# One transformer layer on one core: the first batch's biases, late query projection and late query copies in another order

## The chip, the cores and the metric

The kernel runs on one core of one Trainium2 chip. The metric is the device time of one execution, in microseconds (us); the median of several executions is compared.

## The reference

`x` has the shape 4 x 1024 x 128 (batches, tokens, width), all in float32. The layer is pre-norm attention followed by a routed expert layer, each with a residual:

```python
qkv = layernorm(x) @ qkv_w.T + qkv_b            # 16 heads of 8, per batch
q, k = rotary(q), rotary(k)
attn = softmax(q @ k.T * 8 ** -0.5)             # 1024 x 1024 for each of 64 heads
x = x + (attn @ v) @ proj_w.T + proj_b
z = layernorm(x)
chosen = argmax(z @ gate_w.T)                   # 8 experts
x = x + z + (z @ expert_w[chosen].T)
```

## The kernel before, in words

**Units and turns.** The 64 heads are taken in 16 quads of 4, each quad in two halves of 512 queries. A half is 16 turns, so the main loop has 512 turns (`UNITS`), and a tail of some turns behind it. Every engine walks the same loop `for t in range(END)`; what it does in which turn is written out by hand in constants at the head of the file (T_..., Q_..., `turn_of`). There is no planner: an engine does its list in order and waits on semaphores.

In a turn TensorE makes two "max" tiles (L1055: 128 queries x 512 keys, into one of three single banks `ps_m`), which VectorE reduces to row maxima (L940). From turn `LAG` = 24 on it also makes two "score" tiles of the half that lies 24 turns back (L1140, into one of two double banks `ps_s`), of which ScalarE takes the exponential (L811), and from turn 28 on, every second turn, it multiplies these by the values (L1175). The score matmul carries three more rows than the max matmul: the negated maxima in three bf16 parts. They come from the 16 turns of a half: VectorE's last reduction (L946), four small operations on POOL, a transpose on TensorE in turn `T_ROWS` = 19 of the first half (L1089), a copy on ScalarE into `ms_t` (L768), and a DMA from SP in the next turn into rows of `q_st` (L387, two pieces of 6 KB). TensorE waits for that DMA (`s_mrow`, L1136) at the first score tile of the half.

**Stacks.** For the max and score matmuls q and k are split in three bf16 parts each, and the parts are stacked on partitions in `q_st` and `k_st` by 36 DMAs from SP per batch (L342, L344): 12 for the first half of the queries, 12 for all keys, 12 for the second half of the queries. Quad 0 alone does not use the DMAs: its stacks are picked out by matmuls with 0/1 matrices (`picked`, L1018), copied by VectorE (`first_k`, L860) and ScalarE (`first_q`, L717).

**The first batch's start.** Before the loop, the order on TensorE is: transposes of the weights, four matmuls of two columns each that bring the q and k biases into the permuted order (L988; the bias columns `b_cols` come by a DMA of 1 KB, L356), the rotary tables' first halves (L994), the transposes of the normalised tokens (L970), the projections of the first 512 tokens for k and q (L1005), the late (second 512 tokens) projection of k, the tables' second halves (L994), the late projection of q (L1005 by L1032), the picks of quad 0 (L1018), and then turn 0. The weights wait at L981 counts two DMAs on one semaphore, `w_nat` (192 KB) and `b_cols`. ScalarE copies the biases at L689 and the late projections with bias at L711. POOL multiplies the late halves by the rotary tables (L507, L509) and makes the residues and low parts (L511, L513), while ScalarE makes high and middle parts in turns 3 and 4 for k, 9 and 11 for q (L745, L748). The late k is picked for quad 0 in turn 6, the late q in turn 13. SP's list for batch 0 is two stack copies a turn from turn 0: the first q half, the keys (behind a wait for the low part of the late k), the late q half (behind the low part of the late q, L450 to L452), and all of these stand in its program ahead of the rows DMA of turn 20. All 36 count on one semaphore, and TensorE waits for all of them at turn 32, the start of quad 1 (L1046).

**Rings.** `score_ring` and `max_ring` list in which order the banks are filled; a fill waits until the one two (or three) places earlier has been read.

Of the kernel before, what the change touches and what calls it, by code (L numbers as in the profile page):

```python
# [4 lines left out]
P = 128  # L5
B, N, D = 4, 1024, 128
# [40 lines left out]
T_LATE_HIGH, T_LATE_MIDDLE = (3, 9), (4, 11)  # L47
T_FIRST_K1, T_FIRST_Q1 = 6, 13
T_PV = LAG + 4
T_OUT = LAG + 19  # L50
# [44 lines left out]
def score_ring():  # L95

    yield "weights",
    for n in range(2):
        yield "table", n, 0
    yield "xt", 0, 0  # L100
    yield "xt", 0, 1
    yield "late qk", 1
    for n in range(2):
        yield "table", n, 1
    yield "late qk", 0
    for a in range(2):
        yield "first q", 0, a
    for t in range(END):
        if t == T_FIRST_Q1:
            for a in range(2):  # L110
                yield "first q", 1, a
        for n in range(4):
            if t == T_VALUES0[n]:
                yield "v", 0, n
        for n in range(2):
            if t == T_EXPERTS0[n]:
                yield "expert weights", n
        if t == T_TAIL0:
# [71 lines left out]
def layer_kernel(nc, x, qkv_w, qkv_b, proj_w, proj_b, gate_w, expert_w, ident_rot_c, cos_c, sin_c, rank_c, mine_c, out, parts, max_rows, heads_t, rden_t):  # L190
# [4 lines left out]
    with ctx:  # L195
# [92 lines left out]

        s_x, s_wqkv, s_tables, s_vb, s_rows, s_wtail = sem("x_loaded"), sem("qkv_w_loaded"), sem("tables_loaded"), sem("v_bias_loaded"), sem("tail_rows_loaded"), sem("tail_w_loaded")
        s_ident, s_idbf, s_ones, s_onesl, s_vones = sem("ident_loaded"), sem("ident_bf_made"), sem("ones_made"), sem("ones_placed"), sem("v_ring_ones")  # L290
# [6 lines left out]
        s_prod, s_rope, s_hi, s_res, s_mid, s_lo = sem("rotary_products"), sem("rope_made"), sem("high_part"), sem("first_residue"), sem("middle_part"), sem("low_part")  # L297
        s_stack = [sem("stack_loaded_even"), sem("stack_loaded_odd")]
        s_turned = [sem("q_turned"), sem("k_turned")]
# [38 lines left out]
        def load_stack(eng, b, n):  # L338
            qk, half, j, r = LOAD_ORDER[n] if b else FIRST_ORDER[n]
            heads, rows = slice(j * ROW_TILE, (j + 1) * ROW_TILE), slice(j * ROW_TILE + r * HD, j * ROW_TILE + (r + 1) * HD)  # L340
            if qk:
                eng.dma_start(k_st[rows, b % 2, :, :], split_sb[heads, 1, K_PARTS[r], :]).then_inc(s_stack[b % 2], 16)  # L342
            else:
                eng.dma_start(q_st[rows, b % 2, half, :, :], split_sb[heads, 0, Q_PARTS[r], half * HALF:(half + 1) * HALF]).then_inc(s_stack[b % 2], 16)  # L344

# [6 lines left out]
        def _(sp):  # L352
            load_x0(sp, 0)
            sp.dma_start(w_nat[:, :, :], qkv_w.rearrange("(c p) d -> p c d", p=P)).then_inc(s_wqkv, 16)
            load_x0(sp, 1)
            sp.dma_start(b_cols[:, :], qkv_b[0:2 * D].rearrange("(c p) -> p c", p=P), allow_slow_non_contiguous=True).then_inc(s_wqkv, 16)  # L356
            sp.wait_ge(s_wqkv, 32)
            sp.wait_ge(s_x0[0], 32)
# [15 lines left out]
            for t in range(END):  # L374
# [70 lines left out]
                for b in range(B):  # L445
                    for at in [t - turn_of("stack", b)] if b else [2 * t, 2 * t + 1]:
                        if not 0 <= at < LOADS:
                            continue
                        if b == 0 and at in (EACH, 2 * EACH):
                            sp.wait_ge(s_hi1, at // EACH)  # L450
                            sp.wait_ge(s_mid1, at // EACH)
                            sp.wait_ge(s_lo1, at // EACH)  # L452
                        if b and at == 0:
                            sp.wait_ge(s_lo, 4 * b)
                            sp.wait_ge(s_sfree, S_AT["scores", (b - 1) * BATCH_TURNS - 1 if b > 1 else QUAD_TURNS - 1] + 1)
                        load_stack(sp, b, at)
# [5 lines left out]
        def _(pool):  # L462
# [40 lines left out]
            for n, qk in enumerate((1, 0)):  # L503
                cols = slice(HALF, N)
                pool.wait_ge(s_sfree, S_AT["late qk", qk] + 1)
                for a, table in ((0, cos_t), (1, sin_t)):
# [29 lines left out]
            def split(b, n):  # L536
# [3 lines left out]
                if n == 0:  # L540
                    pool.wait_ge(s_stack[(b - 1) % 2], 16 * LOADS * ((b - 1) // 2 + 1))
                rope, res = rc[:, qk, 0, :], rc[:, qk, 1, :]
# [120 lines left out]
        def _(act):  # L663
# [23 lines left out]
            src = filled_with("weights")  # L687
            nc.scalar.activation(w_t[:, :, :].rearrange("p c d -> p (c d)"), src[:, 0:5 * P], ACT.Copy)
            nc.scalar.activation(b_qk[:, :, :].rearrange("p a b -> p (a b)"), src[:, 5 * P:5 * P + 4], ACT.Copy).then_inc(s_sfree, 1)  # L689

# [7 lines left out]
            xt_copy(0, 0, UT)  # L698
            xt_copy(0, 1, UT)
            def high_first(n, qk):  # L700
                act.wait_ge(s_rope0, n + 1)
                nc.scalar.activation(split_sb[:, qk, 0, 0:HALF], rc[:, qk, 0, :], ACT.Copy).then_inc(s_hi0, 1)
# [4 lines left out]

            def late_qk(qk):
                src = filled_with("late qk", qk)
                for a in range(2):  # L710
                    ins = nc.scalar.activation(rc1[:, qk, a, :], src[:, a * HALF:(a + 1) * HALF], ACT.Identity, bias=b_qk[:, a, qk:qk + 1])  # L711
                ins.then_inc(s_sfree, 1)
# [6 lines left out]
            high_first(0, 1)  # L719
            late_qk(1)  # L720
            high_first(1, 0)
            middle_first(0, 1)
            middle_first(1, 0)
            table_half(1)
            late_qk(0)
            first_q(0)
            for t in range(END):
                hq = due(t, T_OUT, TURNS, HALVES)
                if hq is not None:
# [5 lines left out]
                    if hq == HALVES - 1:  # L735
                        act.wait_ge(s_o, HALVES)
                        need(act, t_an, g - 1)
                        for i in range(QH):
                            act.dma_start(a_raw[:, g % 2, i * BLOCK:(i + 1) * BLOCK],
                                          o_sb[i * CG:i * CG + HD, g % 2, :, :].rearrange("o h (c r) -> o (h c) r", r=BLOCK)).then_inc(t_araw[g % 2], 16)  # L740

                for n, qk in enumerate((1, 0)):
                    if t == T_LATE_HIGH[n]:
# [71 lines left out]
        def _(dve):  # L815
# [21 lines left out]
            for f in range(2):  # L837
# [4 lines left out]
                ins.then_inc(s_xn, 1)  # L842
            dve.wait_ge(s_sfree, S_AT["weights",] + 1)
            for n, qk in enumerate((1, 0)):
# [104 lines left out]
        def _(pe):  # L949
# [30 lines left out]

            pe.wait_ge(s_wqkv, 32)  # L981
            pe.wait_ge(s_idp, 1)
            to = fill_s("weights")
            for qk in range(2):
                mm(to[:, qk * 2 * P:(qk + 1) * 2 * P], w_nat[:, qk, :], id_perm[:, :, :].rearrange("p a f -> p (a f)"), start=True, stop=True)
            mm(to[:, 4 * P:5 * P], w_nat[:, 2, :], ident, start=True, stop=True)
            for a in range(2):
                ins = mm(to[:, 5 * P + 2 * a:5 * P + 2 * a + 2], id_perm[:, a, :], b_cols[:, :], start=True, stop=True)  # L988
            ins.then_inc(s_sfull, 1)

# [8 lines left out]
            tokens_t(0, 0, UT)  # L999
            tokens_t(0, 1, UT)  # L1000
            pe.wait_ge(s_sfree, S_AT["weights",] + 1)
            pe.wait_ge(s_sfree, S_AT["xt", 0, 0] + 1)
# [3 lines left out]

            def late_qk(qk):
                to = fill_s("late qk", qk)
                pe.wait_ge(s_sfree, S_AT["xt", 0, 1] + 1)
                for a in range(2):  # L1010
                    ins = project(to[:, a * HALF:(a + 1) * HALF], qk, a, 1)
                ins.then_inc(s_sfull, 1)
# [14 lines left out]
            for qk in (1, 0):  # L1027
                for a in range(2):
                    project(fill_m("qk", qk, a)[:, :], qk, a, 0).then_inc(s_mfull, 1)
            late_qk(1)  # L1030
            table_half(1)
            late_qk(0)  # L1032
            pe.wait_ge(s_pick, 2)
# [4 lines left out]
            def max_of(t, j):  # L1038
# [6 lines left out]
                if g % PER_BATCH == (1 if b == 0 else 0) and half == 0 and u == 0 and j == 1:  # L1045
                    pe.wait_ge(s_stack[par], 16 * LOADS * (b // 2 + 1))  # L1046
                if t < 2 and j == 1:
# [10 lines left out]
            for t in range(END):  # L1058
                if t < UNITS:
                    for j in (1, 0):  # L1060
                        max_of(t, j)

                for a in range(2):
                    if t == T_FIRST_K1:
# [174 lines left out]
```

## Time and profile before

| | |
|---|---|
| median of 3 runs | 837.54 us (835.37 to 839.44) |
| the profiled execution's own time | 838.88 us |
| its span (first to last instruction) | 837.0 us |
| TensorE busy | 775.1 us (93% of the span) |
| VectorE busy | 697.8 us (83%) |
| ScalarE busy | 604.3 us (72%) |
| POOL busy | 388.1 us (46%) |

Engines are PE (TensorE matmuls), PEld (its weight loads), DVE (VectorE), ACT (ScalarE), POOL (GpSimd) and SP; a q behind the name is the engine's DMA issue. L12 is line 12 of the kernel before. PEclk is the granted clock of TensorE as a share of 2.4 GHz, so 0.50 is 1.2 GHz. The time outside the span is 1.88 us in the profiled execution.

### The profile page before, as it was taken

How to read it: one execution, taken by the hardware profiler on the slowest of the kernel's cores; microseconds unless marked ns; L12 is line 12 of the kernel's file. 1: busy time of each engine (PE TensorE's matmuls, PEld its weight loads, DVE VectorE, ACT ScalarE, POOL GpSimd, SP SyncE). 2: the span in 40 equal slices, each digit the busy share in tenths (PEclk: the TensorE clock that was granted, in tenths of full speed). 3: DMA queues.
4: the chain of work that ended last, by engine and by line, in shares of the span. 5: the costliest groups of instructions: out<-in, count | busy, mean ns of one | idle time of the engine just before them, and what ended most of it. 6: DMA issues, size and time to landing. Idle time of an engine off the chain costs nothing.

```text
span 837.0 us, 14471 instructions
## 1 busy us (share of the span) xinstructions
PE 775.1 (93%) x4972; PEld 259.4 (31%) x4972; DVE 697.8 (83%) x1322; ACT 604.3 (72%) x797; POOL 388.1 (46%) x531
## 2 busy tenths in 40 slices
PE   6886999999999999989999999999999999999975
PEld 3221222223233333323233333323233323333324
DVE  3686788999988989999988989998999999999303
ACT  2312778777788778878788778787787878787861
POOL 5324554235565547255566557242524242424352
PEclk9755999999999999999999999999999999999997
DMA  4253201453101211463101011453201010100110
GB/s 109 40 65 52 52 15 34 52 96 53 46 22 49 56 30 39 60 97 49 50 17 53 28 36 39 58 95 47 53 3 47 8 40 16 30 26 27 35 39 13
DMA packets 49624, 37.18 MB, mean 44 GB/s; under 512 B 20632, under 2 KB 42912, under 8 KB 49552
## 3 DMA queue, kind: packets, MB, share of 16 engines
q1 hardware_dynamic: 48634, 35.77, 21.7%
q8 instruction: 40, 0.66, 0.4%
q10 hardware_dynamic: 918, 0.49, 0.3%
q14 instruction: 32, 0.26, 0.1%
HBM read 15.16 MB, written 2.40 MB: 21 GB/s over the span
## 4 chain that ended last, share of the span: by engine, by line
PE 76%; DVE 12%; ACT 4%; issue 3%; DMA 2%; POOL 1%; SPq 1%; DVEq 0%; ACTq 0%; POOLq 0%
PE ps_o L1175 26%; PE ps_m L1055 18%; PE ps_s L1140 14%; DVE mx L940 9%; PE ps_s L1123 8%; ACT prob L811 3%; PE ps_s L1098 2%; DMA q_st<-ms_t 2%; PE ps_s L978 1%; PE ps_s L1106 1%; PE ps_m L1183 1%; ACT rc L779 1%; PE ps_s L970 1%; PE ps_s L1005 1%; PE ps_s L1113 1%
## 5 line engine op out<-in xcount | busy, mean ns | idle before, releaser
L940 DVE TENSOR_REDUCE mx<-ps_m 128x1 f32<-128x512 f32 x1024 | 638.6, 682 | 67.6 <-PE ps_m L1055 67.1
L811 ACT ACTIVATE prob<-ps_s 128x1024 f32<-128x1024 f32 x512 | 504.1, 1022 | 51.0 <-PE ps_s L1140 36.4
L1055 PE MATMUL ps_m<-k_st,q_st 48*128 48x512 bf16 x1024 | 255.2, 393 | 26.9 <-DVE mx L940 25.9
L1175 PE MATMUL ps_o<-prob,v_ring 128*32 128x512 f32 x2048 | 273.0, 605 | 0.1
L1140 PE MATMUL ps_s<-q_st,k_st 51*128 51x512 bf16 x1024 | 222.3, 385 | 13.7 <-DMA q_st<-ms_t 7.6
L1055 PEld LDWEIGHTS ps_m<-k_st,q_st 48*128 48x128 bf16 x1024 | 73.2, 94 | 317.9 <-DVE mx L940 280.3
L650 POOL TENSOR_TENSOR zm<-z_t,oh_bc 128x1024 f32<-128x1024 f32 x30 | 86.3, 2899 | 19.4 <-DMA oh_bc<-max_rows 19.4
L1123 PE MATMUL ps_s<-ew_t,zm 128*128 128x128 f32 x480 | 86.4, 306 | 4.0 <-POOL zm L650 4.0
L658 POOL TENSOR_TENSOR x<-x,e_sb 128x256 f32<-128x256 f32 x45 | 32.7, 727 | 113.9 <-ACT e_sb L797 111.6
L797 ACT ACTIVATE e_sb<-ps_s 128x128 f32<-128x128 f32 x120 | 33.2, 277 | 71.5 <-PE ps_s L1123 70.0
L1123 PEld LDWEIGHTS ps_s<-ew_t,zm 128*128 128x128 f32 x480 | 65.0, 197 | 34.1 <-issue 20.5
L1140 PEld LDWEIGHTS ps_s<-q_st,k_st 51*128 51x128 bf16 x1024 | 50.9, 93 | 77.2 <-issue 22.2
L1175 PEld LDWEIGHTS ps_o<-prob,v_ring 128*32 128x32 f32 x2048 | 40.3, 108 | 80.8 <-issue 55.8
L566 POOL TENSOR_TENSOR msp<-mneg,zeros 128x16 bf16<-128x16 f32 x32 | 7.1, 223 | 88.0 <-DVE mneg L946 88.0
L624 POOL TENSOR_TENSOR x<-proj_sb,xres 128x256 f32<-128x256 f32 x15 | 10.9, 730 | 62.7 <-ACT proj_sb L786 62.7
L617 POOL TENSOR_TENSOR a_raw<-a_raw,a_rden 128x256 f32<-128x256 f32 x15 | 10.9, 728 | 43.1 <-DMA a_rden<-rden_t 43.1
L636 POOL TENSOR_SCALAR z<-x,mvt,rstdt 128x128 f32<-128x128 f32 x30 | 23.7, 797 | 1.6
L629 POOL TENSOR_SCALAR vepst<-mvt 128x2 f32<-128x2 f32 x15 | 3.4, 229 | 43.6 <-DVE mvt L897 43.6
L685 ACT ACTIVATE v_nat<-ps_s 128x256 f32<-128x256 f32 x16 | 6.1, 383 | 23.3 <-PE ps_s L978 23.3
L734 ACT ACTIVATE o_sb<-ps_o 128x512 f32<-128x512 f32 x32 | 19.3, 602 | 1.2 <-PE ps_o L1175 1.2
L532 POOL TENSOR_TENSOR rc<-rc,cos_t 128x512 f32<-128x512 f32 x12 | 15.4, 1280 | 10.2 <-DMA rc<-rc 10.2
L523 POOL TENSOR_SCALAR xn<-x_sb,mv,rstd 128x128 f32<-128x128 f32 x24 | 18.8, 793 | 0.1
(130 smaller groups left out, 470.8 us busy)
## 6 DMA issues: line engine op xcount, KB each, us to landing
oh_bc<-max_rows SPq DMA_DIRECT2D x15, 512.0 KB, 3.8
q_st<-split_sb SPq DMA_DIRECT2D x96, 64.0 KB
k_st<-split_sb SPq DMA_DIRECT2D x48, 128.0 KB
rc<-rc SPq DMA_DIRECT2D x48, 64.0 KB, 2.0
xres<-in_L_attn_x SPq DMA_DIRECT2D x32, 64.0 KB, 2.3
out<-x SPq DMA_DIRECT2D x31, 64.0 KB, 2.1
a_raw<-o_sb SPq DMA_DIRECT2D x60, 32.0 KB
a_rden<-rden_t SPq DMA_DIRECT2D x15, 128.0 KB
```

What stands on the lines that cost most here:

```text
L523: ins = nc.gpsimd.tensor_scalar(xn[:, f, t, :], x_sb[:, c, :], mv[:, c, 0:1], rstd[:, c:c + 1], ALU.subtract, ALU.mult)
L636: nc.gpsimd.tensor_scalar(z[:, par, u, :], x1[:, par, u, :], mvt[:, par, u, 0:1], rstdt[:, par, u:u + 1], ALU.subtract, ALU.mult).then_inc ...
L650: nc.gpsimd.tensor_tensor(zm[:, :, u * P:(u + 1) * P], z_t[:, g % 2, u * P:(u + 1) * P].rearrange("p (a t) -> p a t", a=1).broadcast_to(over),
L658: nc.gpsimd.tensor_tensor(x1[:, par, :, :], x1[:, par, :, :], e_sb[:, :, part, :], ALU.add).then_inc(t_y1, 1)
L734: nc.scalar.activation(o_sb[:, g % 2, half, :], ps_o[:, :], ACT.Copy).then_inc(s_o, 1)
L797: nc.scalar.activation(e_sb[:, n // PIECES, n % PIECES, :], src[:, 0:D], ACT.Copy).then_inc(s_sfree, 1)
L811: nc.scalar.activation(prob[:, s % SLOTS, :, :].rearrange("p a q -> p (a q)"), src[:, :], ACT.Exp, scale=SCALE).then_inc(s_sfree, 1)
L940: nc.vector.tensor_reduce(mx[:, hq % 2, j, a, tile, half_k:half_k + 1], src[:, :], AX.X, ALU.max).then_inc(s_mfree, 1)
L1055: mm(to[:, :], q_st[rows, par, half, 2 * hg + a, tile * P:(tile + 1) * P], k_st[rows, par, 2 * hg + a, half_k * HALF:(half_k + 1) * HALF], ...
L1123: ins = mm(to[:, 0:D], zm[:, i, u * P:(u + 1) * P], ew_t[:, i, :], start=e == 0, stop=e == E // PIECES - 1)
L1140: ins = mm(to[:, j * HALF:(j + 1) * HALF], k_st[rows, stack_of(g), 2 * hg + a, tile * P:(tile + 1) * P], q_st[rows, stack_of(g), half, 2 * ...
L1175: ins = mm(ps_o[i * CG:(i + 1) * CG, :], v_ring[:, g % 2, tile, i, :], prob[:, (v + i // 2) % SLOTS, i % 2, :], start=tile == 0, stop=tile ...
```

## The change

1. `b_cols` gets a semaphore of its own, so the weight transposes wait for `w_nat` only. The four bias matmuls and the copy of the biases move behind the two token transposes, as an entry of their own in the score ring.
2. The late projection of q leaves its place ahead of the first picks. Its two matmul groups go into the loop, one in turn 1 and one in turn 3, behind that turn's max tiles, each with its own bank and its own ScalarE copy.
3. The 12 late q copies leave their place ahead of the first rows DMA. From turn 21 (`T_LATE_Q`) one is issued in each turn up to 32, on a semaphore of its own (`s_stack0`), for which TensorE waits at turn 48 (the half that reads them) and POOL at the first split of batch 1.

```diff
 T_FIRST_K1, T_FIRST_Q1 = 6, 13
+T_LATE_Q, T_LATE_QK = T_ROWS + 2, (1, 3)
...
     yield "xt", 0, 1
+    yield "biases",
     yield "late qk", 1
     for n in range(2):
         yield "table", n, 1
-    yield "late qk", 0
     for a in range(2):
         yield "first q", 0, a
     for t in range(END):
+        if t in T_LATE_QK:
+            yield "late qk", 0, T_LATE_QK.index(t)
...
-                eng.dma_start(q_st[rows, b % 2, half, :, :], ...).then_inc(s_stack[b % 2], 16)
+                eng.dma_start(q_st[rows, b % 2, half, :, :], ...).then_inc(s_stack[b % 2] if b or not half else s_stack0, 16)
...
-            sp.dma_start(b_cols[:, :], ...).then_inc(s_wqkv, 16)
-            sp.wait_ge(s_wqkv, 32)
+            sp.dma_start(b_cols[:, :], ...).then_inc(s_bqk, 16)
+            sp.wait_ge(s_wqkv, 16)
+            sp.wait_ge(s_bqk, 16)
...
-                    for at in [t - turn_of("stack", b)] if b else [2 * t, 2 * t + 1]:
+                    if b == 0:
+                        now = [2 * t, 2 * t + 1] if t < EACH else [2 * EACH + t - T_LATE_Q] if t >= T_LATE_Q else []
+                    else:
+                        now = [t - turn_of("stack", b)]
+                    for at in now:
...
                 if n == 0:
-                    pool.wait_ge(s_stack[(b - 1) % 2], 16 * LOADS * ((b - 1) // 2 + 1))
+                    pool.wait_ge(s_stack[(b - 1) % 2], stacked(b - 1))
+                    if b == 1:
+                        pool.wait_ge(s_stack0, 16 * EACH)
...
             xt_copy(0, 1, UT)
+            src = filled_with("biases",)
+            nc.scalar.activation(b_qk[...], src[:, 0:4], ACT.Copy).then_inc(s_sfree, 1)
...
             table_half(1)
-            late_qk(0)
             first_q(0)
...
+                if t in T_LATE_QK:
+                    a = T_LATE_QK.index(t)
+                    src = filled_with("late qk", 0, a)
+                    nc.scalar.activation(rc1[:, 0, a, :], src[:, 0:HALF], ACT.Identity, bias=b_qk[:, a, 0:1]).then_inc(s_sfree, 1)
                 for n, qk in enumerate((1, 0)):
                     if t == T_LATE_HIGH[n]:
...
-            dve.wait_ge(s_sfree, S_AT["weights",] + 1)
+            dve.wait_ge(s_sfree, S_AT["biases",] + 1)
...
-            pe.wait_ge(s_wqkv, 32)
+            pe.wait_ge(s_wqkv, 16)
...
-            late_qk(1)
-            table_half(1)
-            late_qk(0)
+            late_k()
+            table_half(1)
             pe.wait_ge(s_pick, 2)
...
-                    pe.wait_ge(s_stack[par], 16 * LOADS * (b // 2 + 1))
+                    pe.wait_ge(s_stack[par], stacked(b))
+                if g == 1 and half == 1 and u == 0 and j == 1:
+                    pe.wait_ge(s_stack0, 16 * EACH)
...
+                if t in T_LATE_QK:
+                    a = T_LATE_QK.index(t)
+                    project(fill_s("late qk", 0, a)[:, 0:HALF], 0, a, 1).then_inc(s_sfull, 1)
```

## Rows read from the trace of the kernel before

**Rows 1.** Windows: start:end length, busy PE, PEld, DVE, ACT, POOL, clock, DMA share, GB/s

```profile
71.60:78.30 6.70, 0.04 (x1) 0.03 (x1) 1.29 (x2) 0.00 (x0) 0.00 (x0) 0.50 0.36 75
78.30:86.30 8.00, 7.93 (x26) 1.95 (x30) 4.61 (x8) 5.15 (x7) 0.00 (x0) 0.50 0.00 0
...
130.00:830.00 700.00, 668.07 (x4541) 224.82 (x4533) 604.00 (x1137) 546.57 (x715) 329.15 (x428) 0.99 0.21 42
```

**Rows 2.** Chain of work that ended last, first 90 us: start, us, what

```profile
4.50 2.61 DMA b_cols<-in_L_attn_qkv_b
...
9.66 0.65 PE ps_s L988 x4
...
33.80 4.86 DVE mx L940 x8
...
67.04 11.01 DMA q_st<-ms_t
...
78.30 0.63 PE ps_s L1140 x2
```

**Rows 3.** Timeline of SP's DMA issues: start, us, line, transfer, count

```profile
2.21 0.60 SPq L354 DMA_DIRECT2D prob<-in_L_attn_qkv_w  x1
...
40.21 7.83 SPq L342 DMA_DIRECT2D k_st<-split_sb  x12
53.04 11.41 SPq L344 DMA_DIRECT2D q_st<-split_sb  x12
66.22 1.56 SPq L387 DMA_DIRECT2D q_st<-ms_t  x2
```

**Rows 4.** DMA view, first 100 us: transfer, issuer, count, KB each, us to landing

```profile
q_st<-split_sb SPq DMA_DIRECT2D x24, 64.0 KB
k_st<-split_sb SPq DMA_DIRECT2D x12, 128.0 KB
...
rc<-rc SPq DMA_DIRECT2D x8, 64.0 KB, 2.0
prob<-in_L_attn_qkv_w SPq DMA_DIRECT2D x1, 192.0 KB, 4.2
...
k_st<-ones ACTq DMA_DIRECT2D x2, 48.0 KB
```

**Rows 5.** Timeline of the start: permuted identity on POOL, weight transposes on PE

```profile
4.80 0.74 POOL L482 COPY prob<-ident_rot 128x32 f32<-128x32 f32 x4
...
7.15 2.08 PE L985 MATMUL ps_s<-prob 128*128 128x256 f32 x4 [7.15 <-DMA b_cols<-in_L_attn_qkv_b]
```

**Rows 6.** Timeline, 20 to 34 us: late projections, tables, picks, first max tiles

```profile
20.44 1.88 PE L1005 MATMUL ps_s<-xn_t,w_t 128*128 128x512 f32 x4
...
23.68 1.12 PE L994 MATMUL ps_s<-prob 8*128 8x512 f32 x2 [0.30 <-ACT prob L711]
...
24.78 1.47 DVE L855 TENSOR_TENSOR split_sb<-rc,split_sb 128x512 bf16<-128x512 f32 x2
...
26.07 3.78 PE L1005 MATMUL ps_s<-xn_t,w_t 128*128 128x512 f32 x4 [1.27 <-ACT cos_t L694]
...
29.64 1.49 PE L1018 MATMUL ps_m<-split_sb,pick 128*128 128x512 bf16 x3
...
33.36 0.39 PE L1055 MATMUL ps_m<-k_st,q_st 48*128 48x512 bf16 x2
```

**Rows 7.** Windows by the level of the clock, columns as in rows 1

```profile
26.10:29.60 3.50, 3.50 (x4) 1.29 (x5) 0.15 (x1) 0.49 (x1) 2.85 (x3) 0.50 0.22 54
...
32.00:38.50 6.50, 5.24 (x21) 1.82 (x19) 5.41 (x9) 2.22 (x5) 1.15 (x1) 1.00 0.57 66
...
48.80:71.60 22.80, 21.49 (x54) 6.47 (x54) 19.27 (x33) 4.29 (x10) 11.40 (x18) 0.50 0.54 64
```

**Rows 8.** Timeline, turns 3 to 5: value matmuls on PE, statistics on DVE

```profile
38.58 0.48 DVE L829 BATCH_NORM_STATS2 bn<-x_sb 128x6 f32<-128x128 f32 x2
...
40.50 1.22 PE L978 MATMUL ps_s<-w_t,xn_t 128*128 128x128 f32 x4
```

More of the change, by code:

```diff
@@ L287, in layer_kernel @@
         ps_o = pb("ps_o", [P, HALF])
-        s_x, s_wqkv, s_tables, s_vb, s_rows, s_wtail = sem("x_loaded"), sem("qkv_w_loaded"), sem("tables_loaded"), sem("v_bias_loaded"), sem("tail_rows_loaded"), sem("tail_w_loaded")
+        s_x, s_wqkv, s_bqk, s_tables, s_vb, s_rows, s_wtail = sem("x_loaded"), sem("qkv_w_loaded"), sem("qk_bias_loaded"), sem("tables_loaded"), sem("v_bias_loaded"), sem("tail_rows_loaded"), sem("tail_w_loaded")
         s_ident, s_idbf, s_ones, s_onesl, s_vones = sem("ident_loaded"), sem("ident_bf_made"), sem("ones_made"), sem("ones_placed"), sem("v_ring_ones")
@@ L297, in layer_kernel @@
         s_prod, s_rope, s_hi, s_res, s_mid, s_lo = sem("rotary_products"), sem("rope_made"), sem("high_part"), sem("first_residue"), sem("middle_part"), sem("low_part")
-        s_stack = [sem("stack_loaded_even"), sem("stack_loaded_odd")]
+        s_stack, s_stack0 = [sem("stack_loaded_even"), sem("stack_loaded_odd")], sem("first_stack_late_q_loaded")
         s_turned = [sem("q_turned"), sem("k_turned")]
@@ L343, in load_stack, with stacked @@
             else:
-                eng.dma_start(q_st[rows, b % 2, half, :, :], split_sb[heads, 0, Q_PARTS[r], half * HALF:(half + 1) * HALF]).then_inc(s_stack[b % 2], 16)
+                eng.dma_start(q_st[rows, b % 2, half, :, :], split_sb[heads, 0, Q_PARTS[r], half * HALF:(half + 1) * HALF]).then_inc(s_stack[b % 2] if b or not half else s_stack0, 16)
+        def stacked(b):
+            return 16 * (LOADS * (b // 2 + 1) - (EACH if b % 2 == 0 else 0))
         def place_ones(eng, par):
@@ L355, in _ @@
             load_x0(sp, 1)
-            sp.dma_start(b_cols[:, :], qkv_b[0:2 * D].rearrange("(c p) -> p c", p=P), allow_slow_non_contiguous=True).then_inc(s_wqkv, 16)
-            sp.wait_ge(s_wqkv, 32)
+            sp.dma_start(b_cols[:, :], qkv_b[0:2 * D].rearrange("(c p) -> p c", p=P), allow_slow_non_contiguous=True).then_inc(s_bqk, 16)
+            sp.wait_ge(s_wqkv, 16)
+            sp.wait_ge(s_bqk, 16)
             sp.wait_ge(s_x0[0], 32)
@@ L504, in _ @@
                 cols = slice(HALF, N)
-                pool.wait_ge(s_sfree, S_AT["late qk", qk] + 1)
+                pool.wait_ge(s_sfree, S_AT[("late qk", 1) if qk else ("late qk", 0, 1)] + 1)
                 for a, table in ((0, cos_t), (1, sin_t)):
@@ L687, in _ @@
             src = filled_with("weights")
-            nc.scalar.activation(w_t[:, :, :].rearrange("p c d -> p (c d)"), src[:, 0:5 * P], ACT.Copy)
-            nc.scalar.activation(b_qk[:, :, :].rearrange("p a b -> p (a b)"), src[:, 5 * P:5 * P + 4], ACT.Copy).then_inc(s_sfree, 1)
+            nc.scalar.activation(w_t[:, :, :].rearrange("p c d -> p (c d)"), src[:, 0:5 * P], ACT.Copy).then_inc(s_sfree, 1)
             def table_half(half):
@@ L699, in _ @@
             xt_copy(0, 1, UT)
+            src = filled_with("biases",)
+            nc.scalar.activation(b_qk[:, :, :].rearrange("p a b -> p (a b)"), src[:, 0:4], ACT.Copy).then_inc(s_sfree, 1)
             def high_first(n, qk):
@@ L706, in middle_first, with late_k @@
                 nc.scalar.activation(split_sb[:, qk, 1, 0:HALF], rc[:, qk, 1, :], ACT.Copy).then_inc(s_mid0, 1)
-            def late_qk(qk):
-                src = filled_with("late qk", qk)
+            def late_k():
+                src = filled_with("late qk", 1)
+                act.wait_ge(s_sfree, S_AT["biases",] + 1)
                 for a in range(2):
-                    ins = nc.scalar.activation(rc1[:, qk, a, :], src[:, a * HALF:(a + 1) * HALF], ACT.Identity, bias=b_qk[:, a, qk:qk + 1])
+                    ins = nc.scalar.activation(rc1[:, 1, a, :], src[:, a * HALF:(a + 1) * HALF], ACT.Identity, bias=b_qk[:, a, 1:2])
                 ins.then_inc(s_sfree, 1)
@@ L985, in _ @@
                 mm(to[:, qk * 2 * P:(qk + 1) * 2 * P], w_nat[:, qk, :], id_perm[:, :, :].rearrange("p a f -> p (a f)"), start=True, stop=True)
[L986 to L989, printed above, removed]
+            mm(to[:, 4 * P:5 * P], w_nat[:, 2, :], ident, start=True, stop=True).then_inc(s_sfull, 1)
             def table_half(half):
@@ L1000, in _ @@
             tokens_t(0, 1, UT)
+            to = fill_s("biases",)
+            pe.wait_ge(s_bqk, 16)
+            for a in range(2):
+                ins = mm(to[:, 2 * a:2 * a + 2], id_perm[:, a, :], b_cols[:, :], start=True, stop=True)
+            ins.then_inc(s_sfull, 1)
             pe.wait_ge(s_sfree, S_AT["weights",] + 1)
@@ L1005, in project, with late_k @@
                 return mm(to, w_t[:, 2 * qk + a, :], xn_t[:, f * HALF:(f + 1) * HALF], start=True, stop=True)
-            def late_qk(qk):
-                to = fill_s("late qk", qk)
+            def late_k():
+                to = fill_s("late qk", 1)
                 pe.wait_ge(s_sfree, S_AT["xt", 0, 1] + 1)
                 for a in range(2):
-                    ins = project(to[:, a * HALF:(a + 1) * HALF], qk, a, 1)
+                    ins = project(to[:, a * HALF:(a + 1) * HALF], 1, a, 1)
                 ins.then_inc(s_sfull, 1)
@@ L1029, in _ @@
                     project(fill_m("qk", qk, a)[:, :], qk, a, 0).then_inc(s_mfull, 1)
-            late_qk(1)
+            late_k()
             table_half(1)
-            late_qk(0)
             pe.wait_ge(s_pick, 2)
```

## The prediction, made before the kernel was run

> **What bounds the kernel now.** I first cut the span into windows. From 130 to 830 us TensorE is busy for 668 of 700 us at the full clock (0.99 of 2.4 GHz) [rows 1], so the 512 turns are bound by TensorE, and whatever makes turn 24 (the first score tiles) begin earlier is kept to the end, unless a wait in between eats it. The change lies wholly ahead of that stage. There the windows show one hole: from 71.6 to 78.3 us TensorE does nothing [rows 1]. The chain of waits names its end: the DMA that places the row maxima starts at 67.04 and takes 11.01 us, to 78.05, and the first score tile follows at 78.30 [rows 2]. The list of SP's issues and the DMA sizes show why so small a transfer takes so long: 12 key copies of 128 KB were issued from 40.21, 12 late query copies of 64 KB from 53.04, and only then, at 66.22, the two row copies [rows 3]. A copy of 64 KB that finds the queue empty lands 2.0 us after its issue [rows 4]. So I read the 11 us as time in the queue. The rest of the start is a chain through TensorE: weight transposes, tables, projections, picks, turn 0 at 33.36.
>
> **Part 1, the biases.** The weight transposes begin at 7.15, released by the bias columns [rows 5], which land at 4.50 + 2.61 = 7.11 [rows 2]. The weights were issued at 2.21 [rows 3] and land 4.2 us later [rows 4], at 6.41; the permuted identity is ready at 4.80 + 0.74 = 5.54 [rows 5]. That is 0.7 us. The four bias matmuls (0.65 us [rows 2]) leave the path ahead of the tables and come back on it behind the token transposes: zero, since TensorE has no gap at either place. The bias copy on ScalarE is needed by VectorE only behind the first projection. Bounds 0 (the weights land no earlier than the biases did) to 0.7; I take 0.7.
>
> **Part 2, the late query projection.** Before, the tables end at 23.68 + 1.12 = 24.80 and the picks begin at 29.64 [rows 6]. Between them lie a wait of 1.27 us for ScalarE's table copy and 3.78 us of projection at the low clock; 4.84 us in all leave the path. The picks need the low parts, which VectorE ends at 24.78 + 1.47 = 26.25 [rows 6]; they come in the order in which the picks ask, and I count no wait. The picks took 3.7 us (29.64 to 33.36), partly at each clock. Three at the low clock take 1.49 [rows 6], so twelve at most 6.0: up to 2.2 us more than before. The clock read 0.50 up to 29.6 and 1.00 from 32.0 on [rows 7], so pulled forward they fall partly into a slower time; I take 0.8 more. Gain up to turn 0: 4.84 - 0.8 = 4.0 us.
>
> Some of it is paid back, for the projection now stands behind the max tiles of turns 1 and 3. Half of it takes 0.94 us at the high clock (half of 1.88) or 1.89 at the low one (half of 3.78) [rows 6]. VectorE is the pace there, 4.86 / 8 = 0.61 us for a tile [rows 2]; with three banks, when TensorE ends a tile, two tiles less the 0.4 us of that matmul and the tile itself are still to be reduced, 1.4 us of work. Turn 1: 1.89 + 0.4 for the next tile - 1.4 = 0.9 us of hole at the low clock, none at the high one. Turn 3 has value matmuls too, 1.22 us at the low clock; VectorE fills 0.48 with statistics [rows 8]. That makes 1.89 + 1.22 + 0.4 - 1.4 - 0.48 = 1.6 at the low clock, some 0.1 at the high one. So 0.1 to 2.5; I take 1.2, between the two, as the same stretch before ran at the full clock from 32.0 to 38.5 but at the low one ahead of it [rows 7].
>
> On ScalarE the high part of the late key (turn 3) now stands behind the second piece of the late query, so the low part of the late key, for which SP waits with the key copies, does not gain all of it: I take 38.2 for their first issue (between 40.2, no gain, and 40.2 less some 4). The key pick in turn 6 asks for the same low part and is about as early; I count no wait. POOL works on the late query only after the late key, so turn 3 is early enough for it.
>
> Parts 1 and 2 make 0.7 + 4.0 - 1.2 = 3.5 us. The lower bound is 0.7 + 4.84 - 2.2 - 2.5 = 0.8. The upper one is 6.2: picks at the high clock, which then end when the low part of q lets them.
>
> **Part 3, the late query copies.** Ahead of the row copies there remain the key copies (1,536 KB) and the two copies of ones (96 KB). Before, 2,412 KB went from 40.21 to 78.05: 37.8 us, 64 KB per us [rows 3, 4]. The remaining 1,644 KB, the rows' 12 KB among them, take 25.8 us: from 38.2 to 64.0. The row copies themselves are issued at 66.2 - 3.5 = 62.7 and, with 2.0 us to land behind the second, are there at about 65.5. TensorE comes to turn 24 at 71.6 - 3.5 = 68.1. The stall of 6.7 us goes, with 2.6 us in hand; if the front gains only 0.8, the keys are gone at 66.0 at the latest and TensorE is there at 70.8. For the stall the bounds are thus 3.7 (the queue 3 us slower than that) and 6.7; I take 6.7.
>
> The 12 copies cost SP 0.65 us each (7.83 / 12 [rows 3]) and the queue 1 us each. SP issues seven of them right behind the rows; they drain by about 72.5, and the next transfer on its list, the turned copies of batch 1, belongs to turn 28, some four turns behind the first score tile: about then. The other five follow, drained by some 85. Who waits for them: POOL at the split in turn 36 and TensorE in turn 48, over 12 us later. I count nothing.
>
> **The sum**: 6.7 + 3.5 = 10.2 us off the profiled execution's 838.88, so 828.7. That execution lies 1.3 us above the median of 837.54; against the median the forecast is **827.3**, its own range 824.6 (6.7 + 6.2 off) to 830.3 (3.7 + 3.5 off).
>
> **The rivals.** The measurement can tell about 0.5%, 4.2 us: faster means under 833.3, slower over 841.7.
>
> *The clock helps too.* From 78.3 to 86.3 TensorE works at the low clock (0.50, 1.2 GHz), right behind its idle time [rows 1]. If that work ran at the full clock, up to half of the 8.0 us would go: 823.3. For it: the idle time goes. Against it: the clock was low from 48.8 to 71.6 already, with TensorE busy 21.5 of 22.8 us [rows 7]; not the stall made it low. The Trainium skill, page "TensorE: Matmul & The Clock Gate", section "What's actually happening", says that idleness throttles the engine and activity releases it; by it the stall would be the cause of the low clock behind it and 4.0 us would come on top of the sum. The trace of the turns before the stall speaks against that. I give it 0.12.
>
> *The front gains little.* If the clock stays low through picks and turns 0 to 3, the front yields 0.8 instead of 3.5: 830.0. Rows 7 show the low clock on both sides of this stretch. 0.15.
>
> *The order of the copies is not what makes the rows late.* If they need their 11 us wherever they stand, turn 24 starts at 62.7 + 0.8 + 11.0 + 0.25 = 74.8 and only the front's 3.5 us remain: 834.0, within 0.5%. Against it is the 2.0 us of a copy on an empty queue [rows 4]. 0.04. With it goes the case that the shift is given back in the first batch, because the turned copies wait behind the late query copies and POOL's rotation comes late: 7 copies by 1 us are the most it could cost, 834. 0.03.
>
> *Slower: the low clock lasts.* The turns from 24 on start cold, as before, and need the full clock: at half of it the steady stage loses 0.95 x 0.5 = 0.48 us in each us [rows 1]. Before, the clock rose 8.0 us after the score tiles began. If it stays low 21 us longer the gain of 10.2 is spent, and at 30 us longer we are 4.2 us above the median; 45 us longer costs 21 us, of which the gain pays half: 848. For it: 22.8 us at the low clock with TensorE 94% busy [rows 7]. Against it: there only the max tiles run; with score tiles beside them the clock rose and stayed at 0.99 [rows 1]. 0.04.
>
> **How the numbers follow.** The forecast has 0.62, and it, the helping clock and the weak front are all faster: 0.89, which I round to 0.88; within 0.5% 0.07; slower 0.05. The range takes in the cases from 823.3 to 830.0 and a queue some us slower: 822.5 to 831.5.
>
> **What would show it.** Right: weight transposes at about 6.4; picks directly behind the tables; turn 0 near 29; SP's late query copies behind the row copies; no DMA wait ahead of the first score tile, which starts near 68; the same distance from there to the end. Wrong: a wait of TensorE for the rows at turn 24, a hole on VectorE of over 2.5 us in turns 1 to 4, or a low clock far beyond 8 us behind the first score tile.

## The result, and the profile after

| | before | changed |
|---|---|---|
| median of 20 runs | 838.92 us | 831.06 us (828.47 to 835.92) |
| ratio to the kernel before | | 0.9914, 95% interval 0.9900 to 0.9928 |
| span of the profiled execution | 837.0 us | 829.4 us |
| first score tile | 78.30 us | 71.48 us |
| from there to the end of the span | 758.7 us | 757.9 us |

The changed kernel is faster by 0.86%, 7.2 us of 838.9, where 10.2 us were forecast. The last two lines say where it came from: 6.8 of the 7.6 us between the two spans were won ahead of the first score tile, and in these two executions the rest of the kernel kept them. So the question is why turn 24 did not start at 68.1. The views of the rows above answer it. Windows of the changed kernel, columns as in rows 1:

```profile
30.80:67.75 36.95, 31.38 (x94) 10.35 (x95) 33.04 (x68) 8.97 (x19) 19.17 (x25) 0.73 0.52 63
67.75:71.45 3.70, 0.00 (x0) 0.00 (x1) 1.27 (x2) 0.00 (x0) 0.16 (x1) 0.50 0.51 92
71.45:79.00 7.55, 7.46 (x26) 1.94 (x30) 4.14 (x7) 4.68 (x6) 0.00 (x0) 0.53 0.04 12
...
130.00:822.00 692.00, 661.48 (x4492) 223.03 (x4492) 596.94 (x1124) 540.62 (x707) 326.06 (x425) 0.99 0.21 43
```

TensorE comes to turn 24 at 67.75 in place of 71.60 [rows 1]: the front gave 3.85 us, where 3.5 were forecast. But a hole is still there, 3.70 us long, and the DMA engines are busy all through it (share 0.51). The chain of waits of the changed kernel, to be held against rows 2:

```profile
2.20 4.31 DMA prob<-in_L_attn_qkv_w
...
14.66 0.85 PE ps_s L1021 x4
...
63.14 8.00 DMA q_st<-ms_t
71.14 0.34 issue
71.48 0.62 PE ps_s L1166 x2
```

The weights are now what TensorE starts on, and the bias matmuls (L1021) stand behind the token transposes. The row copies still take 8.0 us to land, at 71.14, though no late query copy is ahead of them. SP's issues show the order (as rows 3):

```profile
40.42 7.83 SPq L345 DMA_DIRECT2D k_st<-split_sb  x12
...
62.32 1.56 SPq L395 DMA_DIRECT2D q_st<-ms_t  x2
...
64.00 4.78 SPq L347 DMA_DIRECT2D q_st<-split_sb  x7
```

The key copies were issued at 40.42, not at the 38.2 of the forecast. Why is in the timeline of the front (as rows 6 and 8):

```profile
15.38 6.24 PE L1027 MATMUL ps_m<-xn_t,w_t 128*128 128x512 f32 x8
...
25.74 0.60 PE L1040 MATMUL ps_m<-split_sb,pick 128*128 128x512 bf16 x2
...
30.80 0.39 PE L1078 MATMUL ps_m<-k_st,q_st 48*128 48x512 bf16 x2 [0.36 <-issue]
...
36.00 0.69 ACT L761 ACTIVATE prob<-ps_s,b_qk 128x512 f32<-128x512 f32 x1 [1.86 <-PE ps_s L1027]
...
36.58 0.62 ACT L765 ACTIVATE split_sb<-prob 128x512 bf16<-128x512 f32 x1
...
39.17 1.15 POOL L525 TENSOR_TENSOR split_sb<-prob,split_sb 128x512 bf16<-128x512 f32 x1 [0.74 <-ACT split_sb L768]
```

ScalarE makes the high part of the late key (L765) right behind its copy of the second late query piece (L761, 36.00), and POOL ends the low part at 40.3, for which SP waits. The eight projections (L1027) took 6.24 us where they took 4.78 before. Last, the two waits of TensorE at turn 24 and the DMA traffic ahead of it, each line 2 us:

```profile
PEld ps_s L1166 <- DMA k_st<-ones: 4.2, 1, 4.2
PE ps_s L1166 <- DMA q_st<-ms_t: 3.7, 1, 3.7
```

```profile
62.00:64.00 2.00, 2.00 (x4) 0.32 (x4) 2.00 (x4) 0.27 (x1) 2.00 (x3) 0.50 0.54 64
64.00:66.00 2.00, 2.00 (x5) 0.37 (x4) 2.00 (x5) 0.00 (x0) 2.00 (x4) 0.50 0.52 62
66.00:68.00 2.00, 1.73 (x5) 0.46 (x5) 1.94 (x4) 0.38 (x1) 1.91 (x3) 0.50 0.56 82
68.00:70.00 2.00, 0.00 (x0) 0.00 (x0) 1.02 (x2) 0.00 (x0) 0.00 (x0) 0.50 0.56 101
70.00:72.00 2.00, 0.52 (x4) 0.16 (x4) 0.00 (x0) 0.00 (x0) 0.00 (x0) 0.50 0.36 73
```

The share (second last number) hardly changes up to 70, the rate (last) does at 66: up to there the keys go at 62 to 64 GB/s, behind it the ones, the rows and the late queries go faster. The packets of the trace can be told apart by queue and size (2 KB the keys, and the ones on ScalarE's queue; 1 KB the queries; 256 bytes the rows). The 1,573 kB of keys ran from 41.67 to 67.03, the ones from 64.97 to 69.58, the rows from 68.61 to 69.91. Late query copies, issued behind the rows, ran beside these from 65.65 on. So the keys were through 26.6 us after their issue, where the forecast's mean rate gives 24.0, and the 108 KB of ones and rows took 4.1 us more, where it gives 1.7.

### The profile page after: what moved, and what is told of

The parts are those of the page before. It is cut to its first block, busy times and chain, and to the rows that moved or that the text cites. A ratio compares the mean times of both kernels' runs of the same rounds, so it can differ in the third digit from the quotient of the medians.

```text
span 829.4 us, 14471 instructions
## 1 busy us (share of the span) xinstructions
PE 771.2 (93%) x4970; PEld 258.1 (31%) x4972; DVE 697.7 (84%) x1322; ACT 604.8 (73%) x797; POOL 388.9 (47%) x531
## 3 DMA queue, kind: packets, MB, share of 16 engines
q1 hardware_dynamic: 48634, 35.77, 21.6%
## 4 chain that ended last, share of the span: by engine, by line
PE 76%; DVE 13%; ACT 4%; issue 4%; DMA 2%; POOL 1%; SPq 0%; DVEq 0%; ACTq 0%; POOLq 0%
PE ps_o L1201 26%; PE ps_m L1078 18%; PE ps_s L1166 14%; DVE mx L960 10%; PE ps_s L1149 8%; ACT prob L831 3%; PE ps_s L1124 2%; DMA q_st<-ms_t 1%; PE ps_s L1132 1%; PE ps_s L998 1%; PE ps_m L1209 1%; ACT rc L799 1%; PE ps_m L1027 1%; PE ps_s L990 1%; DMA den<-o_sb 1%
## 5 line engine op out<-in xcount | busy, mean ns | idle before, releaser
L1201 PEld LDWEIGHTS ps_o<-prob,v_ring 128*32 128x32 f32 x2048 | 40.3, 108 | 80.7 <-issue 55.6
L544 POOL TENSOR_TENSOR rc<-rc,cos_t 128x512 f32<-128x512 f32 x12 | 15.4, 1283 | 11.0 <-DMA rc<-rc 11.0
L799 ACT ACTIVATE rc<-ps_s,b_qk 128x512 f32<-128x512 f32 x12 | 8.2, 687 | 13.4 <-PE ps_s L1124 13.4
```

The lines of the kernel that those rows point to most:

```text
L1201: ins = mm(ps_o[i * CG:(i + 1) * CG, :], v_ring[:, g % 2, tile, i, :], prob[:, (v + i // 2) % SLOTS, i % 2, :], start=tile == 0, stop=tile ...
```

## The experiments

Ratios are to the kernel before, on the same chip, with 95% intervals. T24 is when TensorE reached turn 24, "start" the first score tile, each from one profiled execution.

**Part 3 taken back** (the order of the issues; the late query copies keep their own semaphore).

```diff
- now = [2 * t, 2 * t + 1] if t < EACH else [2 * EACH + t - T_LATE_Q] if t >= T_LATE_Q else []
+ now = [2 * t, 2 * t + 1]
```

> The changed kernel with part 3 taken back: the 12 late query copies stand ahead of the row copies again. In the changed kernel the first score tile starts at 71.5 us and TensorE stalls 3.7 us ahead of it. Theory Q (the row copies wait for the bytes that stand ahead of them on the DMA engines): keys from 40.4, 2,400 KB at 64 KB per us, rows land near 78, first score tile at 78 or later, stall over 10 us (turn 24 is reached near 67.7), time 6 to 7 us above the changed kernel, that is within 2 us of the kernel before. Rival O (the rows are late for another reason than the late query copies): first score tile stays at 71 to 73, time within 1.5 us of the changed kernel.

Ratio 0.9968 (0.9956 to 0.9979), so part 3 is worth 0.0054, 4.5 us, and parts 1 and 2 without it 2.7 us. Of the 4.5 us, 3.0 are seen at the first score tile (74.43 against 71.48). Its chain and first score tile:

```profile
66.12 7.98 DMA q_st<-ms_t
```

```profile
74.43 0.61 PE L1166 MATMUL ps_s<-q_st,k_st 51*128 51x512 bf16 x2 [8.63 <-DMA q_st<-ms_t]
```

Rival O fell: the stall grew to 8.6 us. But theory Q's number was wrong too: the rows landed at 74.1, not at 78. Behind the keys, with late queries and ones under way, the traffic ran at 122 and 140 GB/s:

```profile
66.00:68.00 2.00, 0.00 (x0) 0.00 (x0) 1.08 (x2) 0.00 (x0) 0.14 (x1) 0.50 0.55 122
68.00:70.00 2.00, 0.00 (x0) 0.00 (x0) 0.00 (x0) 0.00 (x0) 0.00 (x0) 0.50 0.56 140
```

The late query copies held the rows back by 3.0 us (74.1 against 71.1), or 4.0 with the keys issued 1.05 us sooner here, not by the 12 us that 786 kB cost at 64 KB per us.

**Part 2 taken back** (on ScalarE and in the ring as on TensorE).

```diff
             table_half(1)
+            late_k(0)
             pe.wait_ge(s_pick, 2)
...
-                if t in T_LATE_QK:
-                    a = T_LATE_QK.index(t)
-                    project(fill_s("late qk", 0, a)[:, 0:HALF], 0, a, 1).then_inc(s_sfull, 1)
```

> The changed kernel with part 2 taken back: the late query projection stands ahead of the first picks again. Theory Q (the key copies, not TensorE, set when turn 24 can start): turn 0 some 3 us later, turn 24 reached near 71, but the keys are issued at 39.5 to 40.5 as they are in the changed kernel, rows land near 71, the stall shrinks from 3.7 to under 1 us and the time is within 1.5 us of the changed kernel: the front's gain was swallowed. Rival F (the front's gain is real and the stall goes with it): first score tile near 75, time 3 to 4 us above the changed kernel.

Ratio 0.9916 (0.9902 to 0.9929), against 0.9914: no difference. Turn 0 came at 32.90, T24 at 70.5, and the stall shrank:

```profile
71.67 0.61 PE L1160 MATMUL ps_s<-q_st,k_st 51*128 51x512 bf16 x2 [1.17 <-DMA q_st<-ms_t]
```

The keys were issued at 39.99 and the rows landed at 71.4, as with part 2. As theory Q had it, though the stall of 1.2 us is above its bound of 1: with part 2 TensorE comes to turn 24 2.75 us sooner (67.75 against 70.50), and in the changed kernel this ends in a longer stall.

**The ones out of the way.**

```diff
             place_ones(sp, 0)
+            place_ones(sp, 1, 2)
...
-                    place_ones(act, 1)
+                    place_ones(act, 1, 0, 2)
```

The two new arguments are the first and last pair of heads: SP places pairs 2 to 7 of the second stack at the start, ScalarE pairs 0 and 1 in turn 13; TensorE's wait for the ones counts the two more DMAs.

> The changed kernel, in which three quarters of the ones of the second stack (the pairs that the picks of quad 0 do not overwrite) are placed at the start by SP, so ScalarE's two late copies carry 12 KB each in place of 48. Theory T (the ones run on the same DMA engines as the rows, just ahead of them, and TensorE needs both): rows land 2 to 3.5 us earlier, the stall shrinks from 3.7 to 0.5 to 1.5 us, time 2 to 3 us under the changed kernel. Theory Q alone (only the key copies matter): rows land within 0.7 us of 71.1 and the time is within 1 us.

Ratio 0.9884 (0.9866 to 0.9902), 2.5 us under the changed kernel by the middle values; the intervals overlap by 0.0002. The rows land at 62.91 + 5.75 = 68.66 in place of 71.14, and the first score tile starts 2.5 us sooner:

```profile
62.91 5.75 DMA q_st<-ms_t
```

```profile
69.00 0.61 PE L1167 MATMUL ps_s<-q_st,k_st 51*128 51x512 bf16 x2 [1.49 <-DMA q_st<-ms_t]
```

The keys were issued 0.2 us sooner here, so the ones account for 2.3 of the 2.5 us. Theory T holds beside Q: ScalarE's two copies of 48 KB, on another queue and issued at 54, were part of what the rows waited for. The Trainium skill, page "DMA: Bandwidth & Descriptors", section "Queues, rings and completion order", says that a DMA's completion is counted only behind every earlier write of the same DMA engine, across its queues. The landing at 68.66 in place of 71.14 agrees with it, but would also come out if the ones only took the engines' time.

**Six keys behind the rows.**

```diff
- now = [2 * t, 2 * t + 1] if t < EACH else [2 * EACH + t - T_LATE_Q] if t >= T_LATE_Q else []
+ now = [2 * t, 2 * t + 1] if t < EACH - 3 else [2 * EACH - 6 + 2 * (t - T_LATE_Q), 2 * EACH - 5 + 2 * (t - T_LATE_Q)] if 0 <= t - T_LATE_Q < 3 else [2 * EACH + t - T_LATE_Q - 3] if t >= T_LATE_Q + 3 else []
```

> The changed kernel, in which six of the 12 key copies (768 KB) are issued behind the row copies, two a turn from turn 21, and the late query copies behind them. Theory Q: the queue is empty of keys near 54, rows land 2 to 3 us after their issue near 62.3, no stall at turn 24, first score tile near 67.9, time 3 to 4 us under the changed kernel, unless turn 32 then waits for the keys (they need 12 us from 64, to 77; turn 32 would come near 80). Rival: the row copies take their 8 to 9 us all the same, first score tile at 71, no gain; or the wait comes back at turn 32, with the time as it was.

The stall went altogether, the score tiles start at 65.47. The time did not follow: ratio 0.9906 (0.9892 to 0.9921), which cannot be told from the changed kernel's. The chain has a new piece, the rows of the second half, behind keys, queries and the next batch's input; TensorE waits 1.1 us for them:

```profile
88.12 3.38 DMA q_st<-ms_t
```

The 12.8 us won at turn 24 against before were 9.8 when the rows of the second half were issued (87.30 against 97.14), 11 from the next rows to the middle of the kernel, and 7.8 at the last rows (776.92 against 784.74). In this execution 2.5 us went where the clock fell once more, near 560, behind a wait of TensorE of 1.7 us for rows:

```profile
556.00:560.00 4.00, 2.66 (x15) 1.03 (x16) 1.51 (x3) 1.47 (x2) 0.72 (x1) 0.81 0.35 71
560.00:564.00 4.00, 4.00 (x19) 0.79 (x18) 2.00 (x4) 2.45 (x4) 0.72 (x1) 0.50 0.57 66
```

**Part 1 taken back** (the four bias matmuls go back into the bank of the weights).

```diff
             pe.wait_ge(s_wqkv, 16)
+            pe.wait_ge(s_bqk, 16)
...
-            to = fill_s("biases",)
-            pe.wait_ge(s_bqk, 16)
```

> The changed kernel with part 1 taken back: weights and bias columns are waited for together and the bias matmuls stand ahead of the tables again. Theory: the start is 0.6 to 0.9 us later, and with it the picks, the late key's low part, the key copies and the row copies that end the stall, so the time is 0.5 to 1.0 us above the changed kernel (ratio to the kernel before 0.992 to 0.993). Rival: the biases cost nothing in either place, first score tile at 71.5, no difference.

Ratio 0.9916 (0.9901 to 0.9931): no difference. The weights began at 6.93, but turn 0 came at 28.84, two us sooner than in the changed kernel; the projections took 4.70 us there and ended at 20.28 in place of 21.62, which is 1.3 of them. The first score tile came at 69.53, also 2.0 us sooner, and the time does not show it. The theory fell; of its rival the time held, the place of the first score tile did not.

**Early ones and three keys behind the rows**, and the same **with part 2 taken back**. Beside the edit of the early ones:

```diff
- now = [2 * t, 2 * t + 1] if t < EACH else [2 * EACH + t - T_LATE_Q] if t >= T_LATE_Q else []
+ now = [at for at in (2 * t, 2 * t + 1) if at < 2 * EACH - 3] if t < EACH else [2 * EACH - 3 + t - T_LATE_Q] if t >= T_LATE_Q else []
```

> The changed kernel with three quarters of the second stack's ones placed at the start and three of the 12 key copies behind the row copies. With the ones alone the first score tile started at 69.0, behind a stall of 1.5 us. Theory Q: three keys are 6 us of the DMA engines' time, so the rows land before turn 24 is reached, no stall, first score tile near 67.6, time 1 to 2 us under that of the early ones (ratio to the kernel before near 0.986). Rival: as with six keys behind the rows, what is won at turn 24 is given back by a wait at the second half's rows or later, ratio 0.988 to 0.991.

> As the run before it, and with part 2 taken back (late query projection ahead of the picks). Theory: part 2 was worth nothing in the changed kernel only because the queue held turn 24 back; with the queue out of the way turn 24 comes some 3 us later without it (near 70.6), and the time is 2 to 4 us above the run before it. Rival: part 2 is worth nothing anyway, the two runs agree within 1 us.

Ratio 0.9872 (0.9852 to 0.9891) with part 2, median 827.15 us, the fastest of all; 0.9918 (0.9901 to 0.9934) without it; the two intervals lie apart. No stall in either; the score tiles start at 66.49 and 67.91. So with the queue out of the way part 2 is worth 0.0046, 3.9 us by the middle values (the ends of the intervals allow 0.8 to 6.9), and with the queue in the way nothing that shows. Of these 3.9 us 1.4 are seen at turn 24 in the two profiled executions (spans 824.8 and 827.3, 2.5 us apart).

**The second late query piece in turn 5**, so that the late key's parts come first on ScalarE.

```diff
-T_LATE_Q, T_LATE_QK = T_ROWS + 2, (1, 3)
+T_LATE_Q, T_LATE_QK = T_ROWS + 2, (1, 5)
```

> The changed kernel with the second piece of the late query projection in turn 5 in place of turn 3, so that ScalarE makes the high part of the late key without waiting for it. Theory: the low part of the late key, and with it the key copies, come 1.5 to 2.5 us sooner (38 to 39 in place of 40.4), the rows land as much sooner, the stall shrinks from 3.7 to about 2 us, the time falls by 1.5 to 2 us. Rival: the first half's query copies still hold the DMA engines until 40, so the keys move no sooner than before, rows within 0.7 us of 71.1, no difference.

The keys were issued at 37.40, 3.0 us sooner, and the stall was gone (start 67.59): the keys' issue does set the rows' landing. Ratio 0.9899 (0.9882 to 0.9915): of 3.9 us at turn 24 the time shows 1.3 by the middle values, within the intervals. The trace shows where the rest can go. The low clock behind the first score tile ended at 78.3, where it ended at 78.6 in the changed kernel, so it lasted 10.7 us and not 7.1:

```profile
67.60:78.20 10.60, 10.60 (x36) 2.40 (x34) 6.63 (x12) 5.93 (x8) 0.36 (x1) 0.50 0.22 46
78.40:80.00 1.60, 1.60 (x15) 0.46 (x14) 1.60 (x4) 1.48 (x3) 0.00 (x0) 1.00 0.30 82
```

At the rows of the second half 2.2 us of the lead were left (87.72 against 89.93). At 559.6 the clock fell for 3.4 us, as with six keys behind the rows, and behind that nothing was left (spans 829.7 and 829.4).

**Biases between tables and transposes**, on the changed kernel; and three mixtures on the kernel with early ones and three keys.

```diff
             table_half(0)
-            tokens_t(0, 0, UT)
-            tokens_t(0, 1, UT)
             to = fill_s("biases",)
             pe.wait_ge(s_bqk, 16)
...
             ins.then_inc(s_sfull, 1)
+            tokens_t(0, 0, UT)
+            tokens_t(0, 1, UT)
```

> The changed kernel with the four bias matmuls between the tables and the token transposes, in place of between the transposes and the projections. So far the eight projections ahead of the late key took 4.7 to 4.8 us in the two kernels with the biases among the weights and 5.6 to 6.4 us in all seven with the biases right ahead of the projections. Theory C (the small matmuls right ahead of the projections put off the rise of TensorE's clock): the weights still begin near 6.3 and the projections take 4.7 to 5.0, turn 0 starts 1 to 2 us sooner than 30.8. Rival E (the clock rises at a time that the earlier start of the weights shifts, or by chance): the projections take 5.6 to 6.4 again. The time itself: at most 1.5 us under the changed kernel, since the row copies hold turn 24.

> The kernel with early ones and three keys behind the rows, and part 1 taken back (biases among the weights). Nothing holds turn 24 back there, so the front counts in full. Theory C: the weights begin 0.6 us later, the projections take 4.7 in place of 5.8, turn 0 starts about 1 us sooner than 30.0, time 0 to 1.5 us under 827.2 (ratio 0.985 to 0.987). Rival: part 1 is worth its 0.7 us, time 0.7 us above (ratio 0.988).

> The kernel with early ones and three keys behind the rows, with the second late query piece in turn 5. With neither key nor row in the way of turn 24, the sooner key copies should be worth nothing: time within 1 us of 827.2 (ratio 0.986 to 0.988). Rival: the piece in turn 3, beside the value matmuls, cost VectorE a hole of 1 to 2 us that turn 5 does not have: ratio near 0.985.

> All together: early ones, three keys behind the rows, second late query piece in turn 5, biases between the tables and the transposes. If theory C holds, turn 0 starts near 28.5 to 29, first score tile near 65, ratio 0.984 to 0.986; if not, as the run before it.

| kernel | ratio | projections, us | turn 0 | start |
|---|---|---|---|---|
| biases behind tables | 0.9906 (0.9880 to 0.9932) | 5.37 | 28.88 | 69.52 |
| early ones, three keys, part 1 back | 0.9877 (0.9852 to 0.9902) | 4.87 | 29.24 | 66.90 |
| early ones, three keys, late query 1, 5 | 0.9901 (0.9880 to 0.9922) | 6.48 | 30.05 | 67.66 |
| all together | 0.9881 (0.9859 to 0.9902) | 5.76 | 29.64 | 68.71 |

None of these beats 0.9872. With the late query in turns 1 and 5 the expectation missed (829.48 us in place of 827.2); its trace shows the same fall of the clock near 560. "All together" missed too. Theory C is not borne out: with the biases away from the projections these took 5.37 and 5.76 us, and with the biases right ahead of them 5.57 to 6.48. What goes with their length is how early they begin: at 14.5 to 15.4 us in the eleven kernels where they took over 5.3, at 15.6 to 15.8 in the three where they took under 4.9, and they end at 20.0 to 21.6 in all. But these three are also the three with the biases among the weights, and within the eleven an earlier start does not go with a longer time (14.61: 5.37, 15.38: 6.24). So neither reading is shown, and the cause of their length stays open.

## Why the prediction was right or wrong

- **What bounds it**: right for this pair of executions. The gain lay ahead of turn 24, and the rest took 758.7 and 757.9 us. That a gain at turn 24 is kept is not a rule: from the first score tile to the end the fourteen profiled kernels took 757.9 to 762.8 us, the changed kernel the least of all. The low clock behind the first score tile lasted 7.1 us there and up to 10.7 in others.
- **Part 1, 0.7 us**: the start came as forecast, 0.6 us sooner (6.55 against 7.15). What it is worth in time cannot be told: the two pairs of kernels differ by 0.0002 and 0.0005 (0.9914 and 0.9916; 0.9872 and 0.9877), well inside the intervals, and so would 0.7 us be. In the front it was lost again: the projections ended at 21.62 in place of 20.61. Their weight loads begin 0.85 us apart at first and 0.43 later, from 20.6 on where it was 18.3 before. The step left out that this stretch has two speeds. The granted clock reads 1.00 all through it in both traces, so these rows do not tie the two speeds to the clock, and why the second came later is not shown.
- **Part 2, 2.8 us net**: the total came out, its two terms did not, and that is luck. With part 1 the front gave 3.85 us at turn 24, where 3.5 were forecast. But turn 0 came only 2.6 us sooner in place of 4.7: the picks took 5.1 us (25.74 to 30.80), where 4.5 were allowed, and they began at 25.74, not at 24.1. The 1.2 us charged for turns 0 to 23 were a gain of 1.3 instead (36.95 us against 38.24), at a mean granted clock of 0.73 against 0.61. The holes on VectorE that I charged did not open: its first eight reductions run almost without a gap from 31.2 to 36.3, and the clock read 1.00 there, for which the prediction itself had next to no hole. Part 2 alone moves turn 24 by 2.75 us (the run that took it back).
- **Part 3, the stall of 6.7 us goes**: this is the step that failed, and a wait of TensorE for the rows at turn 24 is the first sign of being wrong that the prediction names. The stall went from 6.7 to 3.7 us. The queue was to be through with the rows at 64.0, and they landed at 71.1. 2.2 us of the 7.1 are the keys, issued at 40.42 in place of 38.2, because the late query's copy now stands ahead of the late key's high part on ScalarE (with that copy in turn 5 they were issued at 37.40); the forecast saw this wait and priced it at half. The other 4.9 us are the price of what stayed ahead: keys, ones and rows were given 25.8 us at the mean of 64 KB per us and took 30.7. About half of that, 2.6 us, is the keys, which ran slower than the mean; the rest came behind them, with the ones, the rows and the late query copies that were issued behind the rows and ran beside them. Three quarters of the ones were worth 2.3 us; what the late queries cost the rows from there was not tried. The late query copies that left the place ahead were the cheap part of the mix: 3 to 4 us, not 12. The lower bound of 3.7 for this term was not low enough: 3.0.
- **The sum** treated the front and the queue as terms to be added, with 2.6 us in hand between them. The margin was smaller than the error of the landing, and then only the later of the two counts. Hence 7.2 us and not 10.2. The median of 831.06 lies just above the forecast's own range (824.6 to 830.3).
- **The weak front**, a rival at 830.0, has the nearest number, by chance: the front gave its 3.85 us, and it was the queue that fell short.
- **The clock as a helper**: fell. In the changed kernel the low clock lasts 7.1 us behind the first score tile, before it was 8.0 [rows 1]. In the fastest kernel, where TensorE does not stall at turn 24 at all, it still lasts 7.5:

```profile
60.00:66.40 6.40, 6.40 (x15) 1.46 (x16) 6.40 (x12) 0.82 (x4) 6.40 (x9) 0.50 0.20 34
66.40:74.00 7.60, 7.60 (x24) 1.85 (x22) 5.23 (x9) 4.41 (x7) 0.47 (x1) 0.50 0.51 60
74.00:80.00 6.00, 6.00 (x44) 1.61 (x44) 5.37 (x10) 5.15 (x8) 0.04 (x1) 1.00 0.35 83
```

  TensorE is busy without a gap from 60 to 74 at 0.50, that is 1.2 GHz. The rule that the prediction cites from the Trainium skill, page "TensorE: Matmul & The Clock Gate", section "What's actually happening", would have given 4 us here by its estimate; these rows do not bear it out if activity is read as the profile's busy time.
- **The slower rival** (the low clock lasts) did not come. The rival that the order of the copies is not the reason for the late rows fell with the run that took part 3 back: in the kernel before, the keys' packets had ended at 66.0, and the rows' 11 us from 67.0 on were spent beside the late queries (to 77.1) and the ones (68.0 to 73.4). In the changed kernel the rows are issued 3.9 us sooner, and it is the keys (to 67.0) and the ones that they meet. That the shift is given back in the first batch fell too: the rows of the second half were issued 7.2 us sooner (89.93 against 97.14).

## What to carry to other kernels

In these runs a small transfer that landed late had waited for large ones on the same DMA engines, also from another queue; price each kind of copy ahead at its own rate in the trace, not at a mean over the queue, and look what is issued right behind. Where two chains meet at one point, the time is the later of the two: two gains on different chains do not add, and an edit can look worthless only because the other chain holds the point (part 2: 0 and 3.9 us). A gain at one point is not yet a gain at the end: of 3.9 us at turn 24 in one run 2.2 were left when the rows of the next half were issued, and none at the end. An experiment that takes an edit back tells what it is worth in that kernel, not what it is worth.

## What the runs showed of the hardware that had not been expected

- Copies of one shape went at very different rates at the same share of the DMA engines: the first half's query copies at 67 GB/s (share 0.57, 34 to 36 us, in the changed kernel), traffic that was mostly the late half's at 122 to 140 (share 0.55, in the kernel with part 3 taken back). TensorE was busy in the first stretch and idle in the second, but with the second piece in turn 5 the late copies went at 93 GB/s (66 to 70 us) beside a TensorE without a gap, so idle engines are not the whole reason. What is was not tried.
- The ones, issued by ScalarE at 54.28 in the changed kernel, had no packet moving until 64.97, when the keys on SP's queue were nearly through. With six keys behind the rows they were issued at 52.48, and their first packet ran at 54.03, 1.6 us later; the keys ahead had ended at 52.5.
- The low clock behind the first score tile lasted 7.1 to 10.7 us in the fourteen profiled kernels. Where TensorE waited 1.6 to 1.7 us for rows near 558, the clock fell to 0.50 behind it (three kernels).
- The eight projections of the front took between 4.70 and 6.48 us in fourteen profiled kernels. With turn 0 at 29.7 to 30.8 among the seven with the same work up to there, one profiled execution does not tell a front's gain of 1 us.
